# First slots of a fused attention and feed-forward kernel: transposes of x last, reciprocals ahead of the rotation, subtractions spread, some sums of exponentials on VectorE

**Profile.** How to read it: one execution, slowest core, us unless ns; L and a number is a source line. 1 busy time by engine, 2 the same in 40 slices (tenths; PEclk the granted TensorE clock), 3 DMA queues, 4 the chain that set the end, 5 groups by cost and what they waited for, 6 DMA issues and landing times.

```text
span 432.6 us, 7091 instructions
## 1 busy us (share of the span) xinstructions
PE 399.6 (92%) x2264; PEld 287.3 (66%) x2264; DVE 247.9 (57%) x947; ACT 221.7 (51%) x713; POOL 168.9 (39%) x178
## 2 busy tenths in 40 slices
PE   6289888999898999999999999999999999999996
PEld 2266544667486686858677776858576767888884
DVE  5768888569858849383746548393635333222121
ACT  2668778586745425394857334484948111233000
POOL 4377676535674927071534436090711200000000
PEclk9589999999899999999999999999999999999999
DMA  6996027028631020247553020137371000584001
GB/s 176 334 365 186 27 75 262 13 72 308 255 102 46 0 83 29 81 127 221 169 160 134 24 86 5 55 134 241 105 220 72 24 26 24 173 298 137 26 24 48
DMA packets 28212, 53.51 MB, mean 124 GB/s; under 512 B 3088, under 2 KB 13456, under 8 KB 28048
## 3 DMA queue, kind: packets, MB, share of 16 engines
q1 hardware_dynamic: 27456, 52.97, 37.2%
q10 hardware_dynamic: 720, 0.10, 0.1%
HBM read 40.48 MB, written 12.58 MB: 123 GB/s over the span
## 4 chain that ended last, share of the span: by engine, by line
PE 70%; ACT 11%; DVE 10%; DMA 3%; POOL 2%; issue 2%; SPq 1%; DVEq 0%; POOLq 0%
PE bank L885 26%; PE bank L868 21%; ACT probs L425 6%; PE bank L788 6%; PE bank L831 6%; PE bank L769 3%; PE bank L806 3%; PE bank L821 3%; ACT L455 3%; DMA w_raw<-in_w_t 3%; ACT hidden L451 2%; DVE probs L550 1%; DVE w_split L616 1%; PE bank L762 1%; DVE w_split L611 1%
## 5 line engine op out<-in xcount | busy, mean ns | idle before, releaser
L885 PE MATMUL bank<-w_split,hidden 128*128 128x512 f32 x512 | 129.5, 405 | 0.4 <-DVE w_split L616 0.4
L885 PEld LDWEIGHTS bank<-w_split,hidden 128*128 128x128 f32 x512 | 94.5, 188 | 29.2 <-issue 8.7
L425 ACT ACTIVATE probs<-probs,minus_max 128x128 f32<-128x128 f32 x224 | 86.8, 397 | 21.7 <-DVE minus_max L550 21.7
L868 PE MATMUL bank<-x_t,w_ring 128*128 128x512 f32 x384 | 93.2, 398 | 3.4 <-ACT hidden L451 3.4
L868 PEld LDWEIGHTS bank<-x_t,w_ring 128*128 128x128 f32 x384 | 71.1, 188 | 24.8 <-issue 5.5
L451 ACT ACTIVATE hidden<-bank,bias 128x512 f16<-128x512 f32 x64 | 43.5, 686 | 62.6 <-PE bank L868 61.4
L354 POOL TENSOR_TENSOR probs<-probs,inv_sum 128x512 f32<-128x512 f32 x54 | 56.7, 1071 | 37.0 <-DVE inv_sum L562 36.7
L631 DVE CAST hidden<-hidden 128x512 fp32r<-128x512 f16 x64 | 30.8, 486 | 66.9 <-ACT hidden L451 66.9
L342 POOL TENSOR_TENSOR qk_cos<-qk_normed,rope_cos 128x640 f32<-128x640 f32 x15 | 25.5, 1701 | 103.9 <-DVE qk_normed L539 103.9
L831 PE MATMUL bank<-w_out,mixed_t 128*128 128x512 f32 x128 | 58.5, 599 | 4.5 <-DVE mixed_t L585 4.3
L550 DVE CUSTOM_DVE_ANT_0 probs<-bank,causal 128x128 f32<-128x128 f32 x224 | 49.3, 287 | 10.8 <-PE bank L806 9.8
(11 more groups left out here) (72 smaller groups left out, 449.0 us busy)
## 6 DMA issues: line engine op xcount, KB each, us to landing
w_ring<-w_split_out SPq DMA_DIRECT2D x48, 512.0 KB, 4.2
w_raw<-in_w_t SPq DMA_DIRECT2D x32, 256.0 KB, 5.5
w_split_out<-w_split SPq DMA_DIRECT2D x16, 512.0 KB, 5.2
x_ring<-in_x SPq DMA_DIRECT2D x16, 256.0 KB, 3.2
out<-x_ring SPq DMA_DIRECT2D x16, 256.0 KB, 2.0
ctx_ring<-in_ctx SPq DMA_DIRECT2D x16, 64.0 KB, 3.1
w_out<-in_w_out_t SPq DMA_DIRECT2D x1, 1024.0 KB, 8.3
norm_w<-in_q_norm_w SPq DMA_DIRECT2D x1, 256.0 KB, 3.4
```

The lines of the kernel that those rows point to most:

```text
L425: nc.scalar.activation(row, row, ACT.Exp, bias=minus_max[:, h:h + 1], scale=-1.0, accum_out=prob_sum[:, h:h + 1]).then_inc(exped, 1)
L868: last = nc.tensor.matmul(ps_ffn[f % 2][:, :], halves[:, cols], x_t[:, k, :], start=(k == 0 and half == 0), stop=(k == KC - 1 and half == 1))
L885: last = nc.tensor.matmul(ps_ffn[t % 2][:, :], hidden[:, f, t * P:(t + 1) * P], w_split[:, f, half * D:(half + 1) * D], start=(f == 0 and ...
```

**Timings so far.**

| what | value |
|---|---|
| time, median of 3 runs | 433.2 us (432.8 to 434.8) |
| the profiled execution | 434.41 us, its span 432.6 us |
| busy, share of the span | PE 92%, PEld 66%, DVE 57%, ACT 51%, POOL 39% |
| granted TensorE clock, whole span | 0.98 |
| granted clock, 0 to 10, 10 to 20, 20 to 30, 30 to 40 us | 1.00, 0.61, 0.71, 1.00 |
| PE busy in 0 to 10, 10 to 20, 20 to 30, 30 to 40 us | 7.18, 2.83, 8.04, 9.19 us |
| PE busy in 100 to 120, 120 to 140, 160 to 200 us | 17.26, 18.79, 39.10 us |
| chain that ended last, by engine | PE 70%, ACT 11%, DVE 10%, DMA 3% |

**Computes.**

```python
def attention(q, k, v, q_norm_w, k_norm_w, w_out):      # 16 heads, 4 key/value heads, head size 32
    q = rms_norm(q, q_norm_w); k = rms_norm(k, k_norm_w)
    q = q * cos + rotate_half(q) * sin                  # the same for k
    scores = einsum('bgnqd,bgkd->bgnqk', q, k) / sqrt(32)
    attn = softmax(where(causal, scores, -1e30))
    return einsum('bgnqk,bgkd->bgnqd', attn, v) @ w_out.T
def ffn(x, W0, bias0, W1, bias1):                       # 512 -> 2048 -> 512
    D = gelu(x.astype(float16) @ W0.T + bias0).astype(float16)
    return (D @ W1.T + bias1).astype(float16)
x = x + tanh(g_xattn) * attention(layernorm(x), ctx, ctx, ...)
x = x + tanh(g_ffn) * ffn(layernorm(x), ...)
```

**Change tried.** On TensorE, x's transposes of a slot move from ahead of the probabilities' transposes to the slot's end, two of the four `keep_busy` calls there go, and so does the pair ahead of the last early values. On VectorE the first reciprocals come ahead of the rotation's addition, W0's subtractions move to the end of slot 0 and to slot 5, W1's are spread over the places of slots 6 and 7, and the squared mean of the keys is made with another instruction. On ScalarE the casts of W0 and the copies of x change places. In slots 5, 6, 9, 10, 13 and 14 half the sums of exponentials are made by a reduction on VectorE in place of ScalarE's accumulation.

```diff
@@ -24,7 +24,7 @@
 EPS = 1e-5
 THETA = 10000.0
 MASKED = -1e30
-WARM_UP = 6
+WARM_UP = 8
 
 
 
@@ -50,10 +50,11 @@
 
 
 SPLIT_EARLY = 8
-W0_CASTS = {-1: range(0, 3), 0: range(3, 5), 1: range(5, 6), 2: range(6, 7), 3: range(7, 8)}
-W0_SUBS = {0: range(0, 5), 1: range(5, 6), 2: range(6, 7), 3: range(7, 8)}
+W0_CASTS = {-1: range(0, 2), 0: range(2, 5), 1: range(5, 6), 2: range(6, 7), 3: range(7, 8)}
+W0_SUBS = {0: range(0, 5), 5: range(5, 8)}
 W1_CASTS = {5: range(0, 4), 6: range(4, 12), 7: range(12, 16)}
-W1_SUBS = {5: range(0, 4), 6: range(4, 8), 7: range(8, 16)}
+W1_SUBS_BEHIND = {PLACES * 6 + 2: range(0, 2), PLACES * 6 + 3: range(2, 4), PLACES * 6 + 4: range(4, 6),
+                  PLACES * 6 + 5: range(6, 9), PLACES * 6 + 6: range(9, 12), PLACES * 7 + 1: range(12, 16)}
 
 
 def first_unit(place):
@@ -84,6 +85,11 @@
 def scaled_before(s):
 
     return GROUPS * s - (2 if s > TILES else 0)
+
+
+def sums_apart(s):
+
+    return (2, 3) if s < SEQS and first_unit(PLACES * s + 2) else ()
 
 
 def after(eng, semaphore, value):
@@ -195,6 +201,7 @@
         scored = sem("scored")
         masked = sem("masked")
         exped = sem("exped")
+        added_up = sem("added_up")
         inverted = sem("inverted")
         scaled = sem("scaled")
         scaled_by_dve = sem("scaled_by_dve")
@@ -224,7 +231,7 @@
 
         def x_bank(j):
 
-            return ps_x[j // (TILES - 1) if j < TILES else j % 2]
+            return ps_x[j % 2 if j >= TILES else 1 if j < TILES - 1 else 0]
 
         def probs_of(s):
             return probs_odd if s < EARLY and s % 2 else probs
@@ -387,9 +394,11 @@
                 if s < SEQS:
                     scale_probs(s, 0)
                     scale_probs(s, 1)
+                if s == TILES:
+                    x2_inverse_root(s - 1)
                 if s + 2 < SEQS:
                     inverse_root(s + 2)
-                if s and s % TILES == 0:
+                if s > TILES and s % TILES == 0:
                     x2_inverse_root(s - 1)
                 if s < SEQS and s != TILES:
                     scale_probs(s, 2)
@@ -422,8 +431,12 @@
                 for h in range(groups[0] * PER_GROUP, (groups[-1] + 1) * PER_GROUP):
                     act.wait_ge(masked, HEADS * s + h + 1)
                     row = probs_of(s)[:, h * P:(h + 1) * P]
-                    nc.scalar.activation(row, row, ACT.Exp, bias=minus_max[:, h:h + 1], scale=-1.0,
-                                         accum_out=prob_sum[:, h:h + 1]).then_inc(exped, 1)
+                    if h // PER_GROUP in sums_apart(s):
+                        nc.scalar.activation(row, row, ACT.Exp, bias=minus_max[:, h:h + 1], scale=-1.0)\
+                            .then_inc(exped, 1)
+                    else:
+                        nc.scalar.activation(row, row, ACT.Exp, bias=minus_max[:, h:h + 1], scale=-1.0,
+                                             accum_out=prob_sum[:, h:h + 1]).then_inc(exped, 1)
 
             def cast_w0(f):
                 act.wait_ge(w0_raw_landed[f], 16)
@@ -470,16 +483,17 @@
                 if s:
                     copy_probs(s - 1, 2)
                     copy_probs(s - 1, 3)
+                if s >= 3:
+                    copy_x(s - 3)
                 exponentials(s, (0, 1, 2, 3))
                 copy_queries(s + 1)
+                for f in W0_CASTS.get(s, ()):
+                    cast_w0(f)
                 copy_probs(s, 0)
                 copy_probs(s, 1)
-                for f in W0_CASTS.get(s, ()):
-                    cast_w0(f)
-                if s >= 2:
-                    copy_x(s - 2)
             copy_probs(EARLY - 1, 2)
             copy_probs(EARLY - 1, 3)
+            copy_x(TILES - 2)
             copy_x(TILES - 1)
             for s in range(EARLY, SEQS + 1):
                 place = PLACES * s
@@ -520,8 +534,8 @@
                 dve.wait_ge(aggregated, 2 * s + 2)
 
                 after(dve, rnorm_made, s)
-                nc.vector.scalar_tensor_tensor(k_square[:, :], k_moments[:, 0:1], k_moments[:, 0:1], k_moments[:, 1:2],
-                                               ALU.mult, ALU.add).then_inc(squared, 1)
+                nc.vector.tensor_scalar(k_square[:, :], k_moments[:, 0:1], k_moments[:, 0:1], k_moments[:, 1:2],
+                                        ALU.mult, ALU.add).then_inc(squared, 1)
                 nc.vector.tensor_scalar(radicand[:, 0:1], x_moments[:, s % 2, 1:2], HD * (1 + EPS), HD * EPS * EPS,
                                         ALU.mult, ALU.add).then_inc(radicand_made, 1)
                 dve.wait_ge(squared, s + 1)
@@ -552,7 +566,18 @@
                             in1=causal[:, :], scale=-1.0, scalar=3.0e38, op0=ALU.add, op1=ALU.min,
                             accum_out=minus_max[:, h:h + 1]).then_inc(masked, 1)
 
+            def add_up(s):
+                for g in sums_apart(s):
+                    dve.wait_ge(exped, HEADS * s + (g + 1) * PER_GROUP)
+                    nc.vector.tensor_reduce(prob_sum[:, g * PER_GROUP:(g + 1) * PER_GROUP],
+                                            probs[:, g * D:(g + 1) * D].rearrange("p (n k) -> p n k", k=P),
+                                            mybir.AxisListType.X, ALU.add).then_inc(added_up, 1)
+                if sums_apart(s):
+                    dve.wait_ge(added_up, sum(len(sums_apart(r)) for r in range(s + 1)))
+
             def invert(s, half):
+                if half:
+                    add_up(s)
                 heads = slice(half * HEADS // 2, (half + 1) * HEADS // 2)
                 dve.wait_ge(exped, HEADS * s + (half + 1) * HEADS // 2)
 
@@ -671,17 +696,15 @@
             dve.wait_ge(const_made, 4)
             dve.wait_ge(gates_made, 1)
             for s in range(EARLY):
-                subs = W0_SUBS.get(s, ())
                 normalise(s + 1)
                 mask_and_max(s, (0, 1))
                 if s:
                     copy_mixed(s - 1)
                 mask_and_max(s, (2, 3))
-                for f in subs[:len(subs) - 2]:
-                    split_w0(f)
+                invert(s, 0)
                 add_rope(s + 1)
-                invert(s, 0)
-                moments(s + 2)
+                if s < TILES:
+                    moments(s + 2)
                 if s >= 2:
                     normalise_x2(s - 2)
                 if s:
@@ -693,9 +716,10 @@
                     scale_probs(s, 2)
                     scale_probs(s, 3)
                     normalise_x2(s - 1)
+                    moments(s + 2)
                 elif s:
                     x2_statistics(s - 1)
-                for f in subs[max(0, len(subs) - 2):]:
+                for f in W0_SUBS.get(s, ()):
                     split_w0(f)
             for s in range(EARLY, SEQS + 1):
                 place = PLACES * s
@@ -706,21 +730,22 @@
                 finish(place)
                 if s + 1 < SEQS:
                     normalise(s + 1)
-                if s > EARLY + 1:
-                    for c in W1_SUBS.get(s, ())[:4]:
-                        split_w1(c)
                 if s < SEQS:
                     mask_and_max(s, (0, 1))
+                    if s == EARLY:
+                        mask_and_max(s, (2, 3))
                 copy_mixed(s - 1)
-                if s < SEQS:
+                if s == EARLY:
+                    invert(s, 0)
+                    for f in W0_SUBS.get(s, ()):
+                        split_w0(f)
+                    widen(place)
+                    split_w0(SPLIT_EARLY)
+                elif s < SEQS:
                     mask_and_max(s, (2, 3))
                     invert(s, 0)
-                if s > EARLY + 1:
-                    for c in W1_SUBS.get(s, ())[4:]:
-                        split_w1(c)
-                if s == EARLY:
-                    widen(place)
-                    split_w0(SPLIT_EARLY)
+                for c in W1_SUBS_BEHIND.get(place + 1, ()):
+                    split_w1(c)
                 finish(place + 1)
                 if s + 2 < SEQS:
                     moments(s + 2)
@@ -734,11 +759,10 @@
                         split_w0(SPLIT_EARLY + p)
                     if p > 1:
                         finish(place + p)
+                        for c in W1_SUBS_BEHIND.get(place + p, ()):
+                            split_w1(c)
                     if p == 2:
                         normalise_x2(s - 1)
-                if s <= EARLY + 1:
-                    for c in W1_SUBS.get(s, ()):
-                        split_w1(c)
             for place in range(PLACES * (SEQS + 1), LAST_PLACE):
                 widen(place)
                 finish(place)
@@ -777,7 +801,7 @@
                             after(pe, probs_copied[g + 2], s)
                         else:
                             pe.wait_ge(probs_copied[g - 2], s + 1)
-                        keep_busy(bank, 1)
+                            keep_busy(bank, 1)
 
                     if s == TILES and g >= 2:
```

(11 more changed lines are left out.)

**Predicted.** The prediction took the first five slots to be bound by a round through the engines, not TensorE's work. Gains of 13.9 us, less 2, 0.6 and 1.3 us coming back, left 10 us: 423.2 us, range 418.5 to 428.5 us.

**After the run.** Faster: a run takes 2.6% less time than it did.

The changed kernel takes 422.25 us (421.46 to 422.77, 4 runs) against 433.17 us: 0.9739 of the time before, 95% interval 0.9710 to 0.9769. The profiled execution's span is 421.0 us.

A forecast was written before the change was run, and what follows sets the result against it.

The forecast's parts named there:

- a round through all engines that TensorE waits in: First five slots: bound by the round over VectorE, GpSimd and TensorE; slot 3 takes 13.2 us, TensorE's own work near 10.
- 5.2 us of padding: Two padding pairs fewer in each of five slots, two before the last values, at 0.49 and about 0.43 us each.
- the loop over ScalarE: ScalarE's copies, exponentials, queries, scores and transposes take about 11.3 us, so 2 us of the padding gain comes back.
- the feared way to 439 us: Less padding lowers TensorE's granted clock in two later slots, each some 8 us longer; slower overall given 0.05.
- beside a TensorE that is 98% busy: nothing: Sums of exponentials moved to VectorE: claimed to change nothing in the time.
- the 2.7 us that TensorE waited in slot 6 before: Behind slot 5, VectorE no longer stands at W1's casts ahead of its copies of the probabilities: 2.7 us gained.
- the burst of transfers: W0's chunks 5 to 7 split and stored later, so queued loads, fetches and W1 come bunched: 1.3 us lost.
- the wait of 3.2 us: TensorE's wait for the normalised x2 in three slots, claimed to go since x's transposes come last: 3.2 us.
- two copies of x in a row: They now stand before the first feed-forward product: 0.6 us lost.
- 1.81 us for moving three subtractions: Slot 0: W0's subtractions between masking and rotation go behind, inside TensorE's longest wait of 6.2 us: 1.81 us gained.
- one cast fewer ahead of the first queries: At the start, one cast of W0 fewer: an estimated 1.0 us gained.

**Why the prediction was right in its sum and wrong in its parts.**

The forecast was 423.2 us, and 422.25 us was measured. The frame, a round through all engines that TensorE waits in, bore out: from one application of the values to the next slot 3 took 13.2 us before, 11.4 us after and 12.0 us in the changed kernel with the padding back. That the total came so near is in good part luck: terms that were too large (x's transposes, W0) met terms that were too small (W1, the sums).

**Main cause.** Three parts carry the outcome, each measured by undoing it alone in the changed kernel, where the whole change is worth 11.3 us by the ratio to the kernel before. With W1's subtractions put back at the ends of slots 5 and 6 the kernel was 4.8 us slower (427.36 us), with the padding matmuls put back 4.2 us slower (426.11 us), and with all sums of exponentials on ScalarE again 3.8 us slower (426.02 us). Each is clear of the noise, with 1.5 to 2 us of uncertainty. Together they make 12.8 us, within that noise the whole; each is measured with the others in place, so they need not add up. Of the first scores' gain, 2.09 to 1.17 us with the clock at 1.00 in place of 0.72 from 10 to 15 us, the likely cause is two more warm-up matmuls, which the forecast left out and no run undid alone.

**Padding: right in kind.** The forecast took 5.2 us of padding and gave 2 us back to the loop over ScalarE, 3.2 us in all; 4.2 us were measured, which its uncertainty does not part from either 3.2 or 5.2 us. The granted clock stayed at 1.00 from 30 to 110 us with half the padding gone, so the feared way to 439 us, a fall of the clock in those slots, did not come; it fell later, behind the wait ahead of slot 7's scores.

**Sums on VectorE: the step "beside a TensorE that is 98% busy: nothing" failed.** With all sums on ScalarE again the kernel was 3.8 us slower. The 2% of idle time were not spread out; they were four waits of 0.86 us, each for a gelu that ScalarE reached only behind 16 exponentials and a table load. With eight of the exponentials freed of the accumulator ScalarE reaches the gelu 0.75 us sooner, and the waits are gone.

**W1's subtractions: right in kind, too small.** The forecast took the 2.7 us that TensorE waited in slot 6 before. It should have asked what that wait would be once TensorE comes ten microseconds earlier. With the old places in the changed kernel TensorE waited 7.5 us: W1's fourth chunk was cast only 5.5 us earlier than before (102.09 against 107.60 us), and VectorE waited for it ahead of its copies of the probabilities. So this part does not only win its own wait, it lets the gain of the early slots through. The 1.3 us charged for the burst of transfers could not be told apart. What the forecast missed on the other side is the wait ahead of slot 7's scores, 0.8 us before and 5.1 us after: twelve subtractions and the widening of the hidden rows now stand in slot 6, beside GpSimd's casts. Here is the timeline of the kernel after in and behind that slot (in brackets idle time and what ended it):

```profile
113.28 6.93 POOL L366 CAST w_split<-w_raw 128x512 fp32r<-128x512 f32 x8
...
114.85 2.11 DVE L641 TENSOR_TENSOR w_split<-w_raw,w_split 128x512 fp32r<-128x512 f32 x2
...
117.63 2.11 DVE L641 TENSOR_TENSOR w_split<-w_raw,w_split 128x512 fp32r<-128x512 f32 x2
...
122.55 1.88 DVE L641 TENSOR_TENSOR w_split<-w_raw,w_split 128x512 fp32r<-128x512 f32 x3
124.36 0.41 DVE L656 CAST hidden<-hidden 128x512 fp32r<-128x512 f16 x1
124.69 1.28 DVE L594 COPY probs_t<-bank 128x512 f32<-128x512 f32 x2
...
126.12 2.09 PE L830 MATMUL bank<-k_t,q_t 32*128 32x128 f32 x32 [5.08 <-DVE probs_t L594]
```

A subtraction takes 1.06 us on average while GpSimd casts and 0.63 us once it is done. The scores behind the wait take 2.09 us instead of 1.17 us, at half clock.

**The place of x's transposes: the mechanism failed.** The forecast gave them the wait of 3.2 us. With the transposes put back ahead of the probabilities the kernel took 423.05 us, which cannot be told from the changed kernel, and it was level with it when the values of sequence 4 were applied (74.72 against 74.77 us). The wait for the normalised x2 in it was 0.8 us, two waits of 0.4 us in place of three of 1.1 us. VectorE's chain ahead of that instruction is shorter: by the squared mean in two slots, 1.06 to 0.27 us, and by all the statistics of the next sequence in the third, where they moved behind it. With the reciprocals and the squared mean put back, and x's transposes still last, those values came 2.1 us later, so the two shorten the round itself. That kernel's time, 424.07 us, is not clear of the changed one's; it and the order of x's transposes put back together were not run. The 0.6 us charged for two copies of x in a row ahead of the first feed-forward product show as 0.2 us: TensorE's wait for the copied x there was 1.0 us before and 1.2 us after.

**W0's casts and subtractions: failed.** The forecast booked 1.81 us for moving three subtractions behind slot 0's rotation and 1.0 us for one cast fewer ahead of the first queries. With both as before the kernel took 421.23 us, by the ratio 1.4 us less and not clear of the noise. The 1.81 us did stand in TensorE's wait in slot 0, 6.5 against 4.9 us, but only 0.7 us of it reached the first values, as the cast moved in exchange stands ahead of the copies of the probabilities; and in that trace the cast ahead of the first queries ended before they were ready. Slot 6 was shorter there, its last wait 3.3 us, and the clock stayed up, in a traced execution that was the fastest of four. Why that wait differs, from 3.3 to 7.2 us, between kernels that place W1 alike, is open.

**What to carry to other kernels.**

A wait that ends on a transfer grows by what is gained ahead of it, less what the transfer gains itself: before summing early gains look for the next arrival that moves less, here the landing of W1, 5.5 us earlier behind a lead of 10 us. An engine that is 98% busy may still owe its 2% to one cause that repeats; list its waits by what ended them, not by share. When several parts shorten one round, price the chain that ends the wait, not each part by the wait it stands next to.

**What the hardware showed that was not expected.**

An instruction on 128x1 elements can take a microsecond. VectorE and GpSimd of the kernel before, slot 3:

```profile
60.52 1.06 DVE L523 SCALAR_TENSOR_TENSOR k_square<-k_moments 128x1 f32<-128x1 f32 x1
```

```profile
59.52 2.04 POOL L354 TENSOR_TENSOR probs_odd<-probs_odd,inv_sum 128x512 f32<-128x512 f32 x2 [2.46 <-DVE inv_sum L562]
```

The squared mean ends at 61.58 us, 0.02 us behind GpSimd's scaling. All sixteen of one kernel, minimum, median and maximum in ns, before:

```profile
L523 DVE SCALAR_TENSOR_TENSOR k_square<-k_moments x16: 219/1060/1065, 5.8 to 286.7; 128x1 f32<-128x1 f32 x16
```

and after, where the same values are read as per-partition scalars:

```profile
L537 DVE TENSOR_SCALAR k_square<-k_moments x16: 272/273/274, 5.9 to 276.6; 128x1 f32<-128x1 f32 x16
```

With GpSimd idle the old form took 0.22 us, beside its scaling 1.06 us; the new one takes 0.27 us always, beside the scaling too (at 54.81 us, with GpSimd scaling from 53.09 to 55.60 us). The Trainium skill, "SBUF — State Buffer", "Who interferes with whom", says that a VectorE instruction with two SBUF inputs contends with a GpSimd instruction that reads SBUF, and that the pair of ports the two engines share is an exclusive lock. This case's trace agrees, in these rows and in the subtractions above (1.06 us beside casts, 0.63 us alone).

The granted clock, after TensorE had stood idle ahead of slot 7's scores, in the kernel after (stretch, its length, PE busy, clock, DMA share, GB/s):

```profile
122.00:124.00 2.00, 0.00 (x0) 1.00 0.00 0
124.00:126.00 2.00, 0.00 (x0) 0.73 0.00 0
126.00:128.00 2.00, 1.88 (x32) 0.50 0.00 0
...
132.00:134.00 2.00, 2.00 (x7) 1.00 0.00 0
```

Behind 5.1 us of waiting it fell from 2.4 to 1.2 GHz (1.00 to 0.50) and came back after 131 us. In the changed kernel with W0's casts and subtractions as before the wait there was 3.3 us, and the clock stayed at 1.00. The length of the wait alone does not tell: in the kernel before 2.7 us ahead of slot 6's scores were followed by 0.79 from 110 to 112 us and 0.50 from 112 to 114 us.
